# NF4 lines of a two-layer kernel: half of them in units 2 to 9, the rest in even units from 10 on

### What is the reference?

```python
# layer 0
xn = group_norm(x) * gn_w + gn_b
q, k, v = split(w_qkv @ xn + b_qkv)              # 8 heads of 64
weight = softmax((q * s)^T (k * s), axis=queries)  # 1024 x 1024 for each head
x = x + w_proj @ (weight v) + b_proj
# layer 1
t = tokens(x)
t = t + linear_attention(layer_norm(t))
w_lora = NF4_TABLE[qidx] * scales                # 512 x 512, from codes 0 to 15
t = t + (layer_norm(t) @ w_lora.T) @ W.T
```

### What was edited?

The codes are loaded to another place, right after the projection weights. The first 16 lines (two quarters' tables, now kept in `nf4_early` until each quarter's last fold) run in units 2 to 9, two a unit. The other 16 run in even units from 10 to 24, two a unit, and stand before the shifts in GpSimd's list rather than behind the scaled values. Two of the weight sums move to even units (19 and 21 become 18 and 22), also before the shifts. The load of the key and value weights waits until the first 16 folds are done, and the split of the third pair's output waits for the last line.

```diff
-NF4_PER_UNIT, NF4_FIRST_UNIT = 2, 10
+NF4_FIRST_UNIT, NF4_THIN_UNIT = 2, 10
+NF4_EARLY = 2 * PIECES
 def nf4_steps(k):
-    at = (k - NF4_FIRST_UNIT) * NF4_PER_UNIT
-    return range(max(at, 0), max(0, min(at + NF4_PER_UNIT, NF4_TOTAL)))
+    if k < NF4_FIRST_UNIT:
+        return range(0)
+    if k < NF4_THIN_UNIT:
+        at = 2 * (k - NF4_FIRST_UNIT)
+        return range(at, at + 2)
+    at = NF4_EARLY + k - NF4_THIN_UNIT
+    return range(at, min(at + 2, NF4_TOTAL)) if k % 2 == 0 else range(0)
 def nf4_folds(k):
-    at = (k - NF4_FIRST_UNIT - 1) * NF4_PER_UNIT - 1
-    return range(max(at, 0), max(0, min(at + NF4_PER_UNIT, NF4_TOTAL)))
-W_SUM = {k: (n // 3, n % 3 + 1) for n, k in enumerate((15, 17, 19, 21, 23, 25))}
+    if k <= NF4_THIN_UNIT:
+        at = 2 * (k - NF4_FIRST_UNIT - 1) - 1
+        return range(max(at, 0), max(at + 2, 0))
+    if k == NF4_THIN_UNIT + 1:
+        return range(NF4_EARLY - 1, NF4_EARLY + 1)
+    at = NF4_EARLY + k - NF4_THIN_UNIT - 1
+    return range(at, min(at + 1, NF4_TOTAL))
+W_SUM = {k: (n // 3, n % 3 + 1) for n, k in enumerate((15, 17, 18, 22, 23, 25))}
...
-        nf4_q = place("nf4_q", 64, [P, CH, C], I32)
+        nf4_early = place("nf4_early", 32, [P, 2, C])
+        nf4_q = place("nf4_q", 168, [P, CH, C], I32)
...
             sp.dma_start(raw_p[:, :, :], w_proj).then_inc(wp_loaded, 16)
-            sp.wait_ge(ready["V"], SC)
             sp.dma_start(nf4_q[:, :, :], qidx).then_inc(nf4_q_loaded, 16)
...
             sp.wait_ge(ready["QK"], 8)
+            sp.wait_ge(nf4_folded, NF4_EARLY)
             sp.dma_start(wkv_raw[:, :, :], w_kv).then_inc(wkv_loaded, 16)
...
             def attention_hi_of_raw(pair):
+                if pair == 2:
+                    act.wait_ge(nf4_lined, NF4_TOTAL)
...
             def nf4_fold(step):
-                table = nf4_w[:, c, :]
+                table = nf4_early[:, c, :] if c < 2 else nf4_w[:, c, :]
                 if j == PIECES - 1:
                     dve.wait_ge(nf4_folded, step)
+                    if c == 0:
+                        dve.wait_ge(ready["V"], SC)
-                    nc.vector.scalar_tensor_tensor(out=table, in0=table, scalar=0.0, in1=upper, op0=ALU.min, op1=ALU.add)\
+                    nc.vector.scalar_tensor_tensor(out=nf4_w[:, c, :], in0=table, scalar=0.0, in1=upper, op0=ALU.min, op1=ALU.add)\
...
             def nf4_line_of(step):
                 if step == 0:
                     pool.wait_ge(nf4_q_loaded, 16)
+                    pool.wait_ge(ready["QK"], 4)
+                elif step == NF4_EARLY:
+                    pool.wait_ge(ready["V"], SC)
...
                 if k % 2 == 0:
+                    if k >= NF4_THIN_UNIT:
+                        for step in nf4_steps(k):
+                            nf4_line_of(step)
+                        if k in W_SUM:
+                            w_sum(*W_SUM[k])
                     shifts(k)
                 if k > 0:
                     scaled_values(k - 1)
                 if k % 2 == 1:
                     shifts(k)
-                for step in nf4_steps(k):
-                    nf4_line_of(step)
-                if k in W_SUM:
+                if k < NF4_THIN_UNIT:
+                    for step in nf4_steps(k):
+                        nf4_line_of(step)
+                if k in W_SUM and k % 2 == 1:
                     w_sum(*W_SUM[k])
```

More of the change, by code:

```diff
@@ L110 @@
 NF4_TOTAL = PIECES * CH
-NF4_PER_UNIT, NF4_FIRST_UNIT = 2, 10
+NF4_FIRST_UNIT, NF4_THIN_UNIT = 2, 10
+NF4_EARLY = 2 * PIECES
 def nf4_steps(k):
-    at = (k - NF4_FIRST_UNIT) * NF4_PER_UNIT
-    return range(max(at, 0), max(0, min(at + NF4_PER_UNIT, NF4_TOTAL)))
-def nf4_folds(k):
-    at = (k - NF4_FIRST_UNIT - 1) * NF4_PER_UNIT - 1
-    return range(max(at, 0), max(0, min(at + NF4_PER_UNIT, NF4_TOTAL)))
-W_SUM = {k: (n // 3, n % 3 + 1) for n, k in enumerate((15, 17, 19, 21, 23, 25))}
+    if k < NF4_FIRST_UNIT:
[5 more added lines that the diff above has]
+    return range(at, min(at + 2, NF4_TOTAL)) if k % 2 == 0 else range(0)
+def nf4_folds(k):
+    if k <= NF4_THIN_UNIT:
[5 more added lines that the diff above has]
+    return range(at, min(at + 1, NF4_TOTAL))
+assert [n for k in range(UNITS) for n in nf4_steps(k)] == list(range(NF4_TOTAL))
+assert [n for k in range(UNITS) for n in nf4_folds(k)] == list(range(NF4_TOTAL))
+W_SUM = {k: (n // 3, n % 3 + 1) for n, k in enumerate((15, 17, 18, 22, 23, 25))}
 W_CENTRE = {26: [(0, 0), (0, 1)], 27: [(0, 2), (0, 3)], 28: [(1, 0), (1, 1)], 29: [(1, 2), (1, 3)]}
@@ L1330, in nf4_line_of @@
                     pool.wait_ge(nf4_folded, PIECES * c + j - 3)
-                dst = nf4_w[:, c, :] if j == 0 else nf4_upper[c % 2] if j == 1 else nf4_line[:, NF4_SLOT[j], :]
+                table = nf4_early[:, c, :] if c < 2 else nf4_w[:, c, :]
+                dst = table if j == 0 else nf4_upper[c % 2] if j == 1 else nf4_line[:, NF4_SLOT[j], :]
                 nc.gpsimd.tensor_scalar(dst, nf4_q[:, c, :], -float(first), slope, ALU.add, ALU.mult).then_inc(nf4_lined, 1)
```

### Where does the old version spend its time?

How to read it: one execution, slowest core, us unless ns; L and a number is a source line. 1 busy time by engine, 2 the same in 40 slices (tenths; PEclk the granted TensorE clock), 3 DMA queues, 4 the chain that set the end, 5 groups by cost and what they waited for, 6 DMA issues and landing times.

```text
span 373.8 us, 5194 instructions; the slowest of 8 cores (371.8 to 373.8 us)
## 1 busy us (share of the span) xinstructions
PE 346.3 (93%) x1766; PEld 233.9 (63%) x1766; DVE 265.3 (71%) x403; ACT 174.0 (47%) x418; POOL 179.5 (48%) x299
## 2 busy tenths in 40 slices
PE   0988999999999999998999999999989999999985
PEld 0866665765554455544434567778877778878774
DVE  2598837555568787878798529789995275489776
ACT  1181655554776657654776734523333332123300
POOL 0132121343376777888765388958550500058430
PEclk9999999999999999999999999999999999999999
DMA  7953000003600000000621000600020000000023
GB/s 195 240 184 113 2 2 1 0 3 114 216 11 1 2 0 2 3 0 0 148 78 57 2 1 1 226 0 0 2 76 38 2 1 0 2 0 0 2 84 140
DMA packets 5209, 18.18 MB, mean 49 GB/s; under 512 B 960, under 2 KB 1472, under 8 KB 4288
## 3 DMA queue, kind: packets, MB, share of 16 engines
q1 hardware_dynamic: 5184, 17.86, 15.6%
HBM read 15.76 MB, written 2.10 MB: 48 GB/s over the span
## 4 chain that ended last, share of the span: by engine, by line
PE 47%; DVE 21%; POOL 11%; issue 10%; ACT 5%; DMA 3%; SPq 1%; DVEq 0%; POOLq 0%; ACTq 0%
PE fill L392 10%; PE pv_ps L392 9%; PE scores L392 8%; PE scores L444 7%; DVE neg_max L924 6%; PE pv_ps L457 5%; PE fill L457 4%; DMA raw_qk<-in_w_qk 3%; POOL total L1431 2%; POOL nf_line L1332 2%; POOL vs L1368 2%; DVE ke L1098 2%; POOL factor L1359 1%; DVE centred_t L1066 1%; DVE xn_scaled L1010 1%
## 5 line engine op out<-in xcount | busy, mean ns | idle before, releaser
L774 ACT ACTIVATE probs<-scores,neg_max 128x512 f32<-128x512 f32 x128 | 86.3, 685 | 60.2 <-DVE neg_max L924 60.1
L924 DVE TENSOR_REDUCE neg_max<-scores 128x2 f32<-128x1024 f32 x64 | 76.5, 1216 | 26.7 <-PE scores L444 26.6
L444 PE MATMUL scores<-qq,kk 64*128 64x512 f32 x384 | 54.0, 410 | 1.7 <-ACT probs L774 1.7
L444 PEld LDWEIGHTS scores<-qq,kk 64*128 64x128 f32 x384 | 33.3, 185 | 27.3 <-issue 13.0
L457 PE MATMUL fill<-probs,vs 128*64 128x512 f32 x128 | 30.6, 603 | 3.8 <-POOL vs L1368 3.6
L457 PE MATMUL pv_ps<-probs,vs 128*64 128x512 f32 x128 | 30.7, 604 | 2.3 <-POOL vs L1368 2.2
L392 PE MATMUL pv_ps<-xn,wqk 128*128 128x512 f32 x120 | 29.9, 397 | 1.8 <-DVE xn L1004 1.8
L1342 POOL TENSOR_TENSOR max_shift<-joint_max,neg_max 128x4 f32<-128x4 f32 x32 | 9.4, 295 | 45.7 <-DVE joint_max L931 45.7
L392 PEld LDWEIGHTS pv_ps<-xn,wqk 128*128 128x128 f32 x120 | 22.0, 188 | 8.7 <-issue 4.4
L1368 POOL TENSOR_TENSOR vs<-v_sb,factor 128x128 f32<-128x128 f32 x64 | 24.9, 410 | 2.6 <-POOL factor L1359 0.2
L774 ACT ACTIVATION_READ_ACCUMULATOR probs<-scores,neg_max 128x1 f32 x128 | 25.7, 201 | 0.0
(11 more groups left out here) (193 smaller groups left out, 666.1 us busy)
## 6 DMA issues: line engine op xcount, KB each, us to landing
x_in<-in_x SPq DMA_DIRECT2D x4, 512.0 KB, 7.8
raw_qk<-in_w_qk SPq DMA_DIRECT2D x4, 512.0 KB, 16.7
wkv_raw<-in_w_kv SPq DMA_DIRECT2D x1, 2048.0 KB, 9.0
x_res<-in_x SPq DMA_DIRECT2D x4, 512.0 KB, 7.9
out<-tok SPq DMA_DIRECT2D x7, 256.0 KB, 2.2
raw_v<-in_w_v SPq DMA_DIRECT2D x1, 1024.0 KB, 14.3
raw_p<-in_w_proj SPq DMA_DIRECT2D x1, 1024.0 KB, 6.6
nf_q<-in_qidx SPq DMA_DIRECT2D x1, 1024.0 KB, 5.6
```

The costliest lines, as they stand in the source:

```text
L444: mm = pe.matmul(s_ps[half][:, cols(h)], kk[rows, pair % 2, a, s * P:(s + 1) * P], qq[rows, pair % 2, m, cols(half)], start=(n == 0), stop ...
L774: nc.scalar.activation(probs[at][:, h, cols(half)], s_ps[half][:, cols(h)], ACT.Exp, bias=neg_max[:, at, half, h:h + 1], accum_out=row_sum ...
L924: nc.vector.tensor_reduce(neg_max[:, k % DEEP, half, :], s_ps[half][:, :].rearrange("p (h n) -> p h n", h=2), AX_X, ALU.max, negate=True). ...
```

### How fast was the old version?

| what | value |
|---|---|
| median of 3 runs | 375.69 us |
| profiled execution, its own time | 375.64 us |
| span of its slowest core (core 4) | 373.8 us |
| spans of the 8 cores | 371.8 to 373.8 us |
| TensorE matmul (PE) busy | 346.3 us, 93% |
| VectorE (DVE) busy | 265.3 us, 71% |
| GpSimd (POOL) busy | 179.5 us, 48% |
| ScalarE (ACT) busy | 174.0 us, 47% |
| chain that ended last | PE 47%, DVE 21%, POOL 11%, issue 10% |

### Did it help?

The edit saved 1.7% of the run time.

The changed kernel takes 369.02 us (median of 4 runs, 368.62 to 369.68) where the kernel before took 375.62 us beside it (4 runs, 375.46 to 375.92). The ratio is 0.983, with a 95% interval of 0.9818 to 0.9841. Times in this document are medians of undisturbed executions. The profiled execution of the changed kernel took 368.62 us, with a span of 366.8 us on its slowest core, core 3.

What follows compares the result with a forecast made beforehand. Bound: TensorE's own work in units 8 and 9, and a chain through GpSimd in units 10 to 25. A 5.6 us gain, 0.8 given back and a few tenths for weight sums were summed to about 4.8: 370.9 us, range 368.2 to 373.4.

Steps and rivals of the forecast that it cites:

- GpSimd's order, not its load, bounds units 10 to 25: Even units 10 to 25: two NF4 lines hold the joined sum 1.31 us, and TensorE then idles 0.79 us.
- a gap ahead of the shifts about as long as the two lines: Unit shown before the change: GpSimd idled 1.03 us for the joint maximum, about as long as the two lines last.
- A gain of 0.7 us for each of eight pairs, 5.6 in all: Units 10 to 25: pairs averaging 10.8 us come down toward TensorE's 10.0, 0.7 us taken for each, 5.6 in all.
- a floor of 10.0 us: TensorE's time for a pair of units, 10.0 us, toward which pairs in units 10 to 25 could come down.
- Units 2 to 7 free: Units 2 to 7: TensorE is the limit, so the NF4 lines there should cost nothing.
- Units 8 and 9 from 10.0 to 10.8 us, 0.8 us given back: Units 8 and 9 get the full old load and may go from 10.0 to 10.8 us; 0.8 comes back.
- The two weight sums moved ahead of the shifts costing a few tenths: Units 18 and 22: weight sums add over 1 us each to a full gap; half or less shows, a few tenths.
- The fear that the lines ahead of the shifts delay them in every even unit: Even units 10 to 25: factors over 1 us late, pairs keep 10.8; kernel 377.5 us; chance of slower 0.07.

### Why was the prediction right, and which terms were off?

The main cause of the 6.6 us gain is where the NF4 lines stand in GpSimd's list in units 10 to 25. For each unit GpSimd does a chain of small operations: the shifts (from VectorE's maxima), the joined sum (from the row sums), the factors and the scaled values that TensorE's value product reads. Before, an even unit's two lines stood between the scaled values of the unit before and the unit's own joined sum; the joined sum waited 1.3 us and more behind them, the scaled values of that unit came late, and TensorE idled. Now they run while GpSimd would wait for VectorE's maxima anyway. Units 10 to 25 fell from 85.62 to 78.31 us, with TensorE busy for 78.26 of them.

The runs separate the two halves of the change by the length of units 10 to 25:

| lines in even units stand | four lines a pair | two lines a pair |
|---|---|---|
| behind the scaled values | 85.62 us (the kernel before) | 83.04 us |
| ahead of the shifts | 80.33 us | 78.31 us (the changed kernel) |

The place alone is worth 5.3 us at about the full amount and 4.7 us at the halved one; the halving alone 2.6 us in the old place and 2.0 in the new. Whole runs agree: with the halving alone the kernel took 373.0 us against 374.7 for the kernel before beside it, with the new place and most of the amount put back 370.6 us. (In that cell seven of eight pairs have four lines and the added work writes to spare memory, so it is close to the old amount, not the same; and in the lower row two of the six weight sums stand ahead of the shifts too.) The kernels of the upper right and lower cells all load the codes and weights as the changed kernel does and make the first 16 lines in units 2 to 9, so the new loads are not what the 4.7 us come from; the 2.6 us hold whatever the loads do. Two cuts in the kernel before point to the same spot: shortening only the even units' lines brought it from 375.7 to 369.7 us, shortening as many lines in the odd units to 374.3.

The old place cost time together with VectorE's folds; in the one even unit that had no fold it cost nothing. In the kernel before, the first of the eight pairs, units 10 and 11, took only 9.73 us, with two lines behind the scaled values in unit 10 as elsewhere. No fold ran in unit 10, and the shift and the factor took 0.20 us each there. In the kernel with only the halving, where two folds ran in unit 10, the shift and the factor took 0.65 us each, the joined sum came 0.9 us later after the scores, and the pair took 10.6 us. With the lines ahead of the shifts, and no weight sum beside them, two folds in each unit cost nothing: a pair took 9.73 us.

Point by point, against what was forecast (370.9 us, from 368.2 to 373.4):

- That GpSimd's order, not its load, bounds units 10 to 25: right. With the odd lines put back GpSimd was busy for 67.78 us there, more than the 63.92 before the change, and the stretch was still 5.3 us shorter.
- That GpSimd has a gap ahead of the shifts about as long as the two lines: right, and with the odd units' lines gone it is longer. With the two lines (1.31 us) in it, 1.55 us of idle time were left before the shifts in unit 14.
- A gain of 0.7 us for each of eight pairs, 5.6 in all: the mechanism was right, the size too small. It measured 7.31 us, 0.91 a pair. The forecast came from an average of 10.8 us, which was 10.70 when cut at the scores, and a floor of 10.0 us, read from units 8 and 9 of the kernel before. That floor was the wrong one: unit 8 opens a new pair of heads. In the changed kernel the two pairs of units that open one take 9.97 and 9.98 us, the others 9.70 to 9.74, and TensorE is the limit in both. The right floor stood in the kernel before, in units 10 and 11 at 9.73 us. That pair had nothing to give, so the gain came from seven pairs, 1.04 us each.
- Units 2 to 7 free: right, from unit 2's scores to unit 8's it is 43.19 us before and 43.21 after.
- Units 8 and 9 from 10.0 to 10.8 us, 0.8 us given back: right, 0.96 measured. They run the old order at the old amount, and their trace shows the same late joined sum, with a TensorE wait of 0.65 us.
- The two weight sums moved ahead of the shifts costing a few tenths: wrong for this kernel, the pairs with units 18 and 22 take 9.72 and 9.73 us. Halving makes that room: with the odd units' lines put back the same two pairs took 10.51 and 10.77 us. The forecast's sum left these tenths out as well: 5.6 less 0.8 is already its 4.8.
- Not forecast: units 26 and 27 are 0.39 us shorter. The place does not make this, for with the halving alone they take 9.58 us too. Three folds ran in them before and one after, which may be the reason; no run isolates it.

The sum of the forecast, 4.8 us, thus missed mostly by the 1.7 us that the pairs gained beyond the forecast. The fear that the lines ahead of the shifts delay them in every even unit did not come true; with the odd units' lines put back it did, for the two units where a weight sum joined the lines.

The Trainium skill, "PSUM — Partial Sum Buffer", section "Engine vs sequencer instructions", says that VectorE's and GpSimd's queues are strict FIFO. The trace agrees: in units 8 and 9 the joined sum, whose half weight was there at 95.39 us, began only at 97.39, behind the scaled values and the two lines in its list.

### What carries over to other kernels?

On an engine that serves a long chain with small operations, look first at what stands in its list just ahead of such an operation when its input is ready, and move bulk work into the wait that the engine has anyway; here that gained 4.7 to 5.3 us of units 10 to 25, and halving the bulk 2.0 to 2.6. Take the floor for a repeated stage from a repetition like those that follow, not from one that opens a new group, and look at each repetition before averaging: the one that lost nothing shows what the loss needs. When an experiment puts work back, put it back at the density it had: one fold too many in one unit cost 1.5 us and blurred the first answer.

### What did the runs show of the hardware?

In these traces GpSimd and VectorE slow each other where a fold overlaps an operation of GpSimd. The same small shift takes 0.64 us beside a fold on VectorE and 0.20 us where no fold runs; a fold takes 0.68 us beside that small shift and 1.47 us beside a weight sum on GpSimd (the changed kernel's trace shows both, at 124 and 129 us). Two lines took 1.31 us beside the maxima, which read PSUM, and 1.82 us where the kernel with the halving alone had them run into a fold. The Trainium skill, "GPSIMD Engine Reference", section "1. Specifications", says that GpSimd shares its SBUF interfaces with VectorE, with contention from VectorE instructions that have two SBUF inputs; these rows agree, since the fold has two and the maximum none.
